# Tile 0's queries as split products behind the second keys, and an earlier second normalisation

## The edit

TensorE: the eight-pass `as_is` queries of tile 0 are taken out of their place behind `x_T(1)`, where two small matmuls (`keep_warm`) stand now. They are made as a split product of 12 matmuls, between the second keys and the second queries. `value(0)` goes ahead of `scores(0)`, and `scores(1)` goes behind `value(1)`. VectorE normalises tile 1 ahead of the first weight's low half, and its splits and transposes are reordered. ScalarE makes `xT_high(1)` and the high halves of the q and v weights earlier, and `normal1(2)` stands ahead of `keys_diagonal(1)`.

```diff
--- before.py
+++ after.py
@@ -323,16 +323,16 @@
             square()
             split_hi("k", 0)
             split_hi("k", 1)
+            xT_high(1)
             scaled(k_scaled, k_ps, k_mm, k_scaled_done)
             split_hi("q", 0)
-            xT_high(1)
             split_hi("q", 1)
+            split_hi("v", 0)
+            split_hi("v", 1)
             scaled(q_scaled, q_ps, q_mm, q_scaled_done)
-            split_hi("v", 0)
             keys_diagonal(0)
-            split_hi("v", 1)
+            normal1(2)
             keys_diagonal(1)
-            normal1(2)
             xT_high(2)
             exponent(0)
             load_res(0)
@@ -620,20 +620,20 @@
             x_centred()
             xT_low(0)
             stats1(1)
-            split_lo(dve, "k", 0)
             variance()
             normal1(1)
+            split_lo(dve, "k", 0)
+            xT_low(1)
             split_lo(dve, "k", 1)
+            split_lo(dve, "q", 0)
+            split_lo(dve, "q", 1)
             keys_T(0)
-            split_lo(dve, "q", 0)
-            xT_low(1)
-            split_lo(dve, "q", 1)
+            split_lo(dve, "v", 0)
             queries_T(0)
             stats1(2)
             keys_T(1)
-            split_lo(dve, "v", 0)
+            split_lo(dve, "v", 1)
             queries_T(1)
-            split_lo(dve, "v", 1)
             stats1(3)
             maxima(0)
             shifted(0)
@@ -867,21 +867,23 @@
             twice_variance()
             as_is(k_ps[0], "k", 1, k_mm)
             x_T(1)
-            as_is(q_ps[0], "q", 0)
-            as_is(q_ps[0], "q", 1, q_mm)
+            keep_warm(2)
             hi_hi(k_ps[1], 1, "k", ALL, True)
             lo_hi(k_ps[1], 1, "k", ALL)
             hi_lo(k_ps[1], 1, "k", ALL, k_mm)
+            hi_hi(q_ps[0], 0, "q", ALL, True)
+            lo_hi(q_ps[0], 0, "q", ALL)
+            hi_lo(q_ps[0], 0, "q", ALL, q_mm)
             hi_hi(q_ps[1], 1, "q", ALL, True)
             lo_hi(q_ps[1], 1, "q", ALL)
             hi_lo(q_ps[1], 1, "q", ALL, q_mm)
-            scores(0)
             pe.wait_ge(k_turned, 1)
             value(0)
-            scores(1)
+            scores(0)
             x_T(2)
             pe.wait_ge(q_turned, 1)
             value(1)
+            scores(1)
             pe.wait_ge(k_turned, 2)
             key(2)
             x_T(3)
```

## The computation

```python
x = x + attn(layernorm(x), Wq, bq, Wk, bk, Wv, bv, Wo, bo)
x = x + einsum('bsi,oi->bso', layernorm(x), binarize(weight)) + bias

def attn(x, ...):                      # 16 heads of 32 numbers, x is (4, 1024, 512)
    q, k, v = x @ Wq.T + bq, x @ Wk.T + bk, x @ Wv.T + bv
    q, k = rope(q), rope(k)            # the angle depends on the token alone
    qk = einsum('bshd,bstd->bsht', q, k) / sqrt(32)     # per token: heads against heads
    att = softmax(qk)
    out = einsum('bsht,bstd->bshd', att, v)
    return swapaxes(out, 1, 2).reshape(B, S, E) @ Wo.T + bo
```

## Baseline

| what | value |
|---|---|
| time before, median of 3 (lowest, highest) | 89.63 us (81.91, 90.3) |
| profiled execution: its time, its span | 81.84 us, 79.7 us |
| spans of the 8 cores | 78.9 to 79.7 us |
| granted TensorE clock by core | 0.994 to 1.0 |
| TensorE busy | 73.7 us, 92% |
| VectorE busy | 62.2 us, 78% |
| ScalarE busy | 47.0 us, 59% |
| GpSimd busy | 44.6 us, 56% |
| TensorE's waits seen in the first 50 us | 1.1 us for the first constant, 1.1 us for tile 1's normalised x, 0.4 us for a weight |

### Profiler output for the unedited kernel

The page is one execution under the profiler, slowest core; times in us unless marked ns, Lnnn a source line. Parts: engine busy times, 40 slices in busy tenths (PEclk is TensorE's granted clock), DMA queues, the critical chain, the costliest instruction groups (busy, mean ns, idle before and its releaser), DMA issues.

```text
span 79.7 us, 1480 instructions; the slowest of 8 cores (78.9 to 79.7 us)
## 1 busy us (share of the span) xinstructions
PE 73.7 (92%) x546; PEld 56.6 (71%) x546; DVE 62.2 (78%) x108; ACT 47.0 (59%) x69; POOL 44.6 (56%) x39
## 2 busy tenths in 40 slices
PE   4999795999999999999999999999999999999930
PEld 4995524368767687787877788877757888778920
DVE  3506298999869969979999968599999776987480
ACT  6107355959919657999998585982776353333000
POOL 7910054664999950025071707999996744847530
PEclk9999999999999999999999999999999999999999
DMA  0798999991698747299902939231600000003324
GB/s 1 229 203 217 309 294 313 312 340 59 169 279 271 321 138 98 99 75 289 234 26 48 215 62 307 34 132 23 107 2 0 8 0 0 0 0 120 143 100 163
DMA packets 12582, 11.44 MB, mean 143 GB/s; under 512 B 8736, under 2 KB 8992, under 8 KB 12320
## 3 DMA queue, kind: packets, MB, share of 16 engines
q1 hardware_dynamic: 11712, 9.78, 43.8%
q10 hardware_dynamic: 864, 1.57, 9.1%
HBM read 9.26 MB, written 2.10 MB: 142 GB/s over the span
## 4 chain that ended last, share of the span: by engine, by line
PE 69%; DVE 12%; DMA 9%; issue 2%; POOL 2%; SPq 2%; ACT 1%; DVEq 0%; POOLq 0%
PE b L701 29%; PE b L705 14%; DMA beside<-in_second 9%; PE s_ps L807 5%; PE b L841 4%; PE b L837 4%; PE b L728 4%; PE t_ps L764 3%; DVE wq_lo L602 2%; POOL stat L377 2%; PE s_ps L822 1%; DVE stage_v L615 1%; DVE s_ps L572 1%; PE o_ps L764 1%; PE o_ps L822 1%
## 5 line engine op out<-in xcount | busy, mean ns | idle before, releaser
L391 POOL TENSOR_TENSOR kT<-k_raw,beside 128x512 f32<-128x512 f32 x4 | 7.3, 1813 | 10.1 <-DVE k_raw L546 10.1
L391 POOL TENSOR_TENSOR qT<-q_raw,beside 128x512 f32<-128x512 f32 x4 | 7.3, 1831 | 8.2 <-DVE q_raw L538 8.2
L280 ACT ACTIVATE p_diag<-probT 32x512 f32<-32x512 f32 x16 | 10.1, 629 | 2.8 <-DVE probT L596 2.6
L280 ACT ACTIVATE k_diag<-kT 32x512 f32<-32x512 f32 x16 | 10.1, 629 | 2.3 <-POOL kT L391 1.8
L701 PE MATMUL b<-wo_hi,oT 128*128 128x512 f32 x32 | 8.5, 407 | 0.0
L701 PE MATMUL b<-wv_hi,xT 128*128 128x512 f32 x32 | 8.3, 400 | 0.0
L377 POOL TENSOR_TENSOR stat<-stat,minus_half 128x1 f32<-128x1 f32 x4 | 4.1, 1044 | 6.5 <-DVE stat L478 6.5
L701 PEld LDWEIGHTS b<-wv_hi,xT 128*128 128x128 f32 x32 | 5.8, 188 | 1.5 <-issue 0.2
L701 PEld LDWEIGHTS b<-wo_hi,oT 128*128 128x128 f32 x32 | 5.7, 188 | 1.7 <-issue 0.6
L701 PE MATMUL b<-wk_hi,xT 128*128 128x512 f32 x24 | 6.5, 412 | 0.0
L701 PE MATMUL b<-wq_hi,xT 128*128 128x512 f32 x24 | 6.3, 402 | 0.0
(11 more groups left out here) (108 smaller groups left out, 173.4 us busy)
## 6 DMA issues: line engine op xcount, KB each, us to landing
stage_k<-in_wk SPq DMA_DIRECT2D x4, 256.0 KB, 6.1
stage_q<-in_wq SPq DMA_DIRECT2D x2, 512.0 KB, 9.7
stage_v<-in_wv SPq DMA_DIRECT2D x2, 512.0 KB, 11.8
stage_q<-in_wf SPq DMA_DIRECT2D x1, 1024.0 KB, 8.1
stage_k<-in_wo SPq DMA_DIRECT2D x1, 1024.0 KB, 11.2
x_res<-in_res ACTq DMA_DIRECT2D x4, 256.0 KB, 4.7
v_t<-v_mem SPq DMA_DIRECT2D x4, 256.0 KB, 4.6
out<-stage_v SPq DMA_DIRECT2D x3, 256.0 KB, 2.0
```

The source lines that it names most:

```text
L280: last = act.activation(dst[t % 2][quad, r * E:(r + 1) * E], src[quad, :], ACT.Copy)
L391: return pool.tensor_tensor(dst[:].rearrange("p (n h) -> p n h", h=H), src[:].rearrange("p (h n) -> p n h", h=H), small[:, at].unsqueeze(1 ...
```

## Timing with the edit

The edit cost 1.2% of the run time.

Over 13 executions of each kernel the changed one has a median of 83.18 us (82.18 to 89.42) and the kernel before 89.54 us (81.91 to 90.3). These medians can't be set against each other, as both kernels have executions near 89 us in which some cores show a granted clock near 0.84, so from here on every time, ratio and median is taken from executions and cores at full clock. Of these the changed kernel has eight, with a median of 82.92 us, and the kernel before has two, 81.91 and 81.95 us. The changed kernel takes 1.0121 of the time before, with a 95% interval of 1.0077 to 1.0166: about 1.0 us slower (0.0121 x 81.9), and within 2%.

What follows compares the result with a forecast made beforehand. TensorE was taken to bound the kernel from 13.5 to 50 us. The terms -0.64 + 0.64 + 0.2 + 1.0 gave +1.2 us on 81.9 us, about 83.1 us, range 81.6 to 84.2 us.

Steps and rivals of the forecast that it cites:

- the stall: TensorE ahead of tile 2's scores: it waits about 1.0 us for GpSimd's bias, and nothing is won back later.
- The step that failed: Front, behind tile 1's transposes: ScalarE starts the high part at their end, 13.51 us, and TensorE idles until about 14.15 us.
- Work of the queries: TensorE, tile 0's queries: 3.44 us of float32 work leaves, 2.80 us of split matmuls comes, 0.64 us less.
- The idle front: TensorE behind tile 1's transposes: idle while ScalarE makes the high part in 0.59 us, giving back 0.64 us.
- The waits for splits: TensorE, splits of keys and queries: they arrive just in time, with 0.2 us allowed for such waits.
- VectorE's delay: VectorE from the second maxima to the transpose of tile 2's queries: it stays 1.5 to 2 us behind.
- The slack of 0.57 us: Before tile 2's scores: GpSimd's bias ends at 42.03 us, TensorE's scores stand at 42.60 us, 0.57 us of slack.

Runs made afterwards that it cites:

- the second profile: Nothing changed: the changed kernel profiled once more, read on all eight cores, 79.5 to 80.5 us.

## Looking back

### Why the prediction was right or wrong

**Main cause.** The kernel is 1.0 us slower (1.0121, 1.0077 to 1.0166) because tile 1's scores now stand behind its values on TensorE. VectorE's second maxima come next in its fixed order, wait 0.70 us for them, and run 1.49 us later relative to tile 2's keys on TensorE than before (before: 1.35 us ahead of their start, 29.55 against 30.90 us; after: 0.14 us behind it, 30.00 against 29.86 us). Every VectorE operation up to the transpose of tile 2's queries inherits that, and TensorE stands idle for 0.74 us ahead of tile 2's scores. Two runs show it. With this move alone (and the third tile's normalisation ahead of the second diagonal of keys on ScalarE, which it needs) made in the kernel before, it took 1.008 of its time (1.0045 to 1.0115) and had 0.72 us of that wait. With the denominators put ahead of the waiting maxima in the changed kernel, the wait fell to 0.3 us or less and the time to 1.005 (1.001 to 1.0091).

**Outcome.** It was forecast that the kernel gets slower by 1.2 us, from 81.9 to 83.1 us, and that it stays within 2%. It was slower by 1.0 us, with a median of 82.92 us. The figure is near, but the sum behind it is not right: it lacked a gain of about half a microsecond, allowed 0.2 us for waits that most cores don't have, and put the stall too high. The traces add up to 0.6 to 0.7 us, so that the time came out near the forecast is in part luck.

**The step that failed.** The forecast took the end of tile 1's transposes, 13.51 us before, as fixed, and began TensorE's new idle time there: "Now it can start right behind the transposes' end at 13.51 us". It put the gain of an earlier normalisation at nothing without a reason. The change moves that end. VectorE normalises tile 1 ahead of the subtraction that makes the first half of the key weight's low part, and GpSimd's power of one column, which the normalisation waits for, took 0.56 us instead of 1.40 us once that subtraction no longer ran beside it. The normalisation then starts 1.90 us behind the start of tile 1's statistics instead of 2.74 us (11.05 - 9.15 and 12.26 - 9.52 us on core 4), and the transposes start at 11.74 us instead of 12.19 us as a median of the cores. That is less than the 0.84 us gained ahead of them, as on four of the six cores they now stand behind the float32 keys. With only this undone in the changed kernel, they started at 12.25 us, tile 2's scores 0.4 to 0.6 us later, and the median span of a core was 80.35 instead of 80.0 us. So a gain of 0.3 to 0.6 us was missing from the sum. With only this done in the kernel before, the time was 0.9962 of before (0.9922 to 1.0001), at the edge of noise, and in its profile other waits took up all of the 0.7 us that the transposes came earlier: tile 2's scores started at 41.97 us against 41.94 us.

**Work of the queries.** The forecast that 3.44 us of float32 matmuls give way to 2.80 us of split ones was right: with the float32 ones put back in the new place, the interval from the transposes to tile 2's scores grew by 0.63 us. In the time this did not appear, 1.0111 (1.008 to 1.0142) against 1.0121 (1.0077 to 1.0166) on another occasion. Intervals as wide as these leave room for a few tenths of a microsecond, and where the rest went is open.

**The idle front.** TensorE's idle time behind the transposes, while ScalarE makes tile 1's high part, was forecast to give back 0.64 us. It is 0.77 us on core 4 (12.32 to 13.09 us), and the eight matmuls behind it take 2.10 instead of 1.87 us. Against that, tile 0's values no longer stand behind scores, behind which their first eight matmuls took 2.06 us, and these now take 1.87 us. In all the stretch from the transposes to tile 2's keys is 0.17 us longer (18.21 against 18.04 us), so the forecast of "gives it back" holds.

**The waits for splits.** The 0.2 us allowed for waits for the split weights' low halves were nothing on most cores. On the two slowest cores of one profile they were 0.6 and 0.3 us, through the late landing of the value weight. The forecast had no word on how cores differ, while the metric takes the slowest.

**VectorE's delay.** The delay up to the transpose of tile 2's queries was put at 1.5 to 2 us and was 1.49 us against TensorE's start of tile 2's keys, none of it absorbed. (By core 4's clock it is only 0.46 us, 40.11 against 39.65 us, as everything ahead of it began earlier on that core.) The slack of 0.57 us, from the end of GpSimd's bias at 42.03 us to tile 2's scores at 42.60 us in the kernel before, was right. TensorE's stall was put at 1.0 us and measured 0.74 us. 1.49 - 0.57 = 0.92 us is how much longer the stretch from the start of tile 2's keys to its scores became (12.62 against 11.70 us). Of the 0.18 us that are not a wait, 0.10 us are the first matmuls of tile 2's keys, which now follow scores directly (1.97 instead of 1.87 us to the start of the next four), and 0.08 us are an overlap: before, the scores started 0.08 us ahead of the end that the profile gives for the matmuls in front of them (41.59 + 1.09 = 42.68 us), and behind the wait that overlap is gone.

**The sum as measured.** On core 4 the stretch from the transposes to tile 2's scores grew by 1.09 us (0.17 + 0.92), with 1.02 us as the median over cores. The earlier transposes give back 0.45 us as a median, which leaves 0.56 us at tile 2's scores (42.50 against 41.94 us), and 0.74 us in the second profile. The median span of a core says the same where both kernels ran side by side, 80.0 against 79.3 us. The rest up to 1.0 us in the time isn't fully accounted for. That figure rests on only two executions of the kernel before, and its interval reaches down to 0.6 us. The late value weight on single cores is what the traces show toward it, as the time is that of the slowest core.

### What to carry to other kernels

An operation moved back on a saturated engine is paid for by the engine that waits for it in a fixed order: look up which operation of the other engine reads its result, what stands behind that one, and how much slack the next meeting point has. Ready work put ahead of the waiting operation took over half of it back here. And before a start time is taken as fixed in a sum, follow its own chain back through the reordered part: a small operation on a neighbouring engine may have been waiting for one that was moved.

### What the runs showed of the hardware

GpSimd's power on one column (128x1) was slow or fast depending on what VectorE did. In the kernel before, the subtraction of two 128x1024 operands starts first on VectorE (timeline of core 4):

```profile
10.60 1.22 DVE L149 TENSOR_TENSOR wk_lo<-stage_k,wk_hi 128x1024 fp32r<-128x1024 f32 x1
```

and the chain of the same core has the power beside it and the normalisation behind:

```profile
10.83 1.40 POOL stat L377
12.23 0.02 issue
12.26 0.56 DVE xn L491
```

The power ends at 12.23 us, 0.41 us behind the subtraction's end. In the changed kernel, whose subtraction comes later, the same links are:

```profile
10.46 0.56 POOL stat L377
11.02 0.03 issue
11.05 0.56 DVE xn L491
```

With the subtraction put back ahead of the normalisation in the changed kernel, the two first powers took 2.01 us again instead of 1.17 us. And a later power of the changed kernel, that of tile 2, meets another such subtraction on core 4 and takes 1.57 us:

```profile
21.98 1.18 DVE L149 TENSOR_TENSOR wv_lo<-stage_v,wv_hi 128x1024 fp32r<-128x1024 f32 x1
...
22.00 1.57 POOL L377 TENSOR_TENSOR stat<-stat,minus_half 128x1 f32<-128x1 f32 x1
```

The Trainium skill, page "SBUF — State Buffer", section "Who interferes with whom", states that a VectorE instruction with two SBUF inputs contends with a GpSimd instruction that reads SBUF. This trace agrees, with 1.40 and 1.57 us beside such a subtraction and 0.56 us without it.

The second thing was only read from the traces, and no run tests it: on the chain, the first eight 128x512 matmuls of a product take 1.87 us behind others of their kind, 2.06 us behind scores and 2.10 us behind the idle stretch, 0.2 us more each time. By their starts on the timeline (to the start of the next four) it is 1.87, 1.97 and 1.93 us on core 4. So about 0.1 us is a slower pace, and the other 0.1 us is overlap with the matmuls in front, which the chain counts into the row.
